# An 8-bit quantised feed-forward block: one clip bound instead of two, one more rounding on ScalarE, and the spread of the output range moved between the transposes

## The edit

Three edits, all in the quantised block. No other instruction of any engine changes, and the queues of POOL and SP are the same.

1. **Input clip.** The lower bound is dropped: the only bound kept is an upper one, and it is applied after ROUNDER has been taken off, in the same DVE instruction, straight into `UQ`, for both blocks. ACT's subtraction for block 0 and DVE's for block 1 go. The three small instructions for the bounds become one on ACT (`q_zero`: minus the minimum times the inverse step, plus ROUNDER) and one on DVE.
2. **Inner rounding.** `ON_DVE` holds one tile instead of two: ACT rounds five of the six tiles, DVE one.
3. **Output range.** PE waits for `or_ready` and spreads the range after the second pair of token tiles instead of after the fifth.

```diff
-        ON_DVE = (1, 4)
+        ON_DVE = (1,)
...
             act.wait_ge(S["q_stats"], 6)
+            nc.scalar.activation(qs[:, 26:27], qs[:, 17:18], ACT.Identity, scale=qs[:, 23:24], bias=cst[:, 1:2]).then_inc(S["q_zero"], 1)
             for c in range(2):
...
-            act.wait_ge(S["q_clip"], 1)
-            nc.scalar.activation(UQ[:, 0, :], UR[:, 0, :], ACT.Identity, bias=qs[:, 62:63]).then_inc(S["q_ui"], 1)
             act.wait_ge(S["padded"], 6)
...
                 last.then_inc(S["oq_turned"], 1)
-            pe.wait_ge(S["or_ready"], 1)
-            spread(bank[3], 40, 2)
+                if n == 1:
+                    pe.wait_ge(S["or_ready"], 1)
+                    spread(bank[3], 40, 2)
...
             st.add(v.tensor_scalar(qs[:, 50:56], qs[:, 50:56], qs[:, 22:23], None, ALU.mult))
-            limits(16, 23, 26, 27)
+            dve.wait_ge(S["q_zero"], 1)
+            st.add(v.tensor_scalar(qs[:, 27:28], qs[:, 26:27], -(ROUNDER + 255.0), -1.0, ALU.add, ALU.mult))
             dve.wait_ge(S["q1_scaled"], 3)
             v.tensor_scalar(q1[:, 3:KH, :], qw1[:, 3:KH, :], ROUNDER + 127.0, -ROUNDER, ALU.min, ALU.add).then_inc(S["q1_ready"], 1)
 
+            st.wait()
+            dve.wait_ge(S["padded"], 6)
             for c, n, _x in blocks:
                 dve.wait_ge(S["q_u"], c + 1)
-                v.tensor_scalar(UR[0:n, c, :], UR[0:n, c, :], qs[0:n, 26:27], qs[0:n, 27:28], ALU.max, ALU.min).then_inc(S["q_clip"], 1)
-            dve.wait_ge(S["q_clip"], 2)
-            dve.wait_ge(S["padded"], 6)
-            v.tensor_scalar(UQ[0:DB, 1, :], UR[0:DB, 1, :], -ROUNDER, None, ALU.add).then_inc(S["q_ui"], 1)
+                v.tensor_scalar(UQ[0:n, c, :], UR[0:n, c, :], -ROUNDER, qs[0:n, 27:28], ALU.add, ALU.min).then_inc(S["q_ui"], 1)
...
             rounded(ON_DVE[0])
             for m in range(KH):
-                if m == 3:
-                    rounded(ON_DVE[1])
                 if m in ON_DVE:
```

More of the change, by code:

```diff
@@ L408, in build @@
             ld_q ld_small outw_scaled
-            q_sqrt q_csb q_stats ranges_all q_u q_clip q_ui q1_scaled q1_ready q1_turned q1_out rstd_ready q2_ready q2_turned q2_out
+            q_sqrt q_csb q_stats ranges_all q_u q_zero q_ui q1_scaled q1_ready q1_turned q1_out rstd_ready q2_ready q2_turned q2_out
             hq_mm hg_ready ham_ready hs_ready hr_ready hi_ready ot_mm ot_read ot_ready or_ready
```

## The program it belongs to

```
cs  = 2 ** round_ln(...)                       # a power of two per input feature
xq  = fq_act_asym(x / cs)                      # input, asymmetric 8 bits
h   = gelu(xq @ fq_weight(w1 * cs).T + b1)     # 192 -> 768
hq  = fq_act_sym(h)                            # inner, symmetric 8 bits
out = fq_act_asym(hq @ fq_weight(w2).T + b2)   # 768 -> 192, output, asymmetric 8 bits

def fq_act_asym(x):
    xmin, xmax = minimum(x.min(), 0), maximum(x.max(), 0)
    scale = maximum((xmax - xmin) / 255, EPS)
    zp = round(-xmin / scale)
    q = clip(round(x / scale) + zp, 0, 255)
    return (q - zp) * scale
def fq_act_sym(x):
    scale = maximum(abs(x).max() / 127, EPS)
    return clip(round(x / scale), -128, 127) * scale
```

## Baseline

| | |
|---|---|
| median of 3 runs | 735.29 us (730.75 to 736.48) |
| the profiled execution | 732.9 us, span 730.9 us, mean granted TensorE clock 0.934 |
| PE busy | 633.8 us (87%) |
| DVE, ACT, POOL busy | 490.0, 383.2, 277.1 us |
| the stretch of the block that is changed | about 262 to 317 us of the span |

### Its profile

The page is one execution under the profiler, slowest core; times in us unless marked ns, Lnnn a source line. Parts: engine busy times, 40 slices in busy tenths (PEclk is TensorE's granted clock), DMA queues, the critical chain, the costliest instruction groups (busy, mean ns, idle before and its releaser), DMA issues.

```text
span 730.9 us, 13424 instructions
## 1 busy us (share of the span) xinstructions
PE 633.8 (87%) x4912; PEld 566.1 (77%) x4912; DVE 490.0 (67%) x1269; ACT 383.2 (52%) x875; POOL 277.1 (38%) x292
## 2 busy tenths in 40 slices
PE   3759898899899556568999999989999999999993
PEld 3659775569898432357888888979999999999993
DVE  3668688674604877657777785488587768677761
ACT  1349876873433466455665643442255656556540
POOL 5340525344301415042323353001244756666633
PEclk9959999999999756679999999999999999999997
DMA  6600000215000580300000110103095876768733
GB/s 181 120 1 5 1 1 1 98 50 147 1 0 1 148 150 0 120 0 5 4 4 4 25 72 2 48 1 120 19 320 153 250 234 198 261 177 254 200 95 69
DMA packets 27585, 64.67 MB, mean 88 GB/s; under 512 B 5951, under 2 KB 19152, under 8 KB 25184
## 3 DMA queue, kind: packets, MB, share of 16 engines
q0 software_dynamic: 12640, 46.90, 21.8%
q1 hardware_dynamic: 13116, 16.04, 8.3%
q10 hardware_dynamic: 1764, 0.88, 0.5%
HBM read 58.55 MB, written 5.74 MB: 88 GB/s over the span
## 4 chain that ended last, share of the span: by engine, by line
PE 46%; DVE 6%; issue 2%; ACT 2%; POOL 1%; DMA 0%; POOLq 0%; DVEq 0%; ACTq 0%
PE bank L1949 11%; PE bank L1909 4%; PE bank L1912 4%; PE bank L1913 4%; PE bank L1910 4%; PE bank L1911 4%; PE bank L1818 2%; PE bank L1754 2%; PE bank L1797 2%; DVE amx L2559 1%; PE bank L1774 1%; PE bank L1804 1%; PE bank L1716 1%; PE bank L1780 1%; DVE big L2565 1%
## 5 line engine op out<-in xcount | busy, mean ns | idle before, releaser
L2655 DVE TENSOR_SCALAR big<-bank 128x256 f32<-128x256 f32 (+1 forms) x126 | 52.3, 415 | 52.9 <-PE bank L1913 52.6
L1328 ACT ACTIVATE big<-bank 128x256 f32<-128x256 f32 (+1 forms) x126 | 47.5, 379 | 48.9 <-PE bank L1913 48.9
L811 POOL TENSOR_TENSOR big<-big,arc 128x423 f32<-128x423 f32 (+1 forms) x48 | 37.8, 814 | 73.6 <-DVE arc L2579 73.6
L837 POOL DMA_INDIRECT total<-big,goal x32 | 54.1, 1692 | 23.9 <-issue 17.5
L1909 PE MATMUL bank<-x_lead,w_lead 128*128 128x256 f32 x192 | 56.4, 294 | 0.0
L1912 PE MATMUL bank<-x_both,w_lead 128*128 128x256 f32 x192 | 54.4, 283 | 0.0
L1913 PE MATMUL bank<-x_both,w_rest 128*128 128x256 f32 x192 | 54.1, 282 | 0.0
L1911 PE MATMUL bank<-x_lead,w_rest 128*128 128x256 f32 x192 | 54.1, 282 | 0.0
L1910 PE MATMUL bank<-x_rest,w_lead 128*128 128x256 f32 x192 | 54.0, 281 | 0.0
L2666 DVE SCALAR_TENSOR_TENSOR big<-big 128x256 f32<-128x256 f32 (+1 forms) x126 | 50.4, 412 | 0.0
L844 POOL DMA_INDIRECT big<-x_rows,origin x32 | 34.0, 1061 | 33.9 <-DVE goal L2712 20.1
(11 more groups left out here) (542 smaller groups left out, 2022.9 us busy)
## 6 DMA issues: line engine op xcount, KB each, us to landing
big<-in_patches SPq DMA_DIRECT2D x2, 768.0 KB, 8.6
areg<-in_e_gate_up SPq DMA_DIRECT2D x1, 1536.0 KB, 6.5
shared_lead<-in_e_gate_up POOLq DMA_DIRECT2D x1, 1536.0 KB, 7.2
wreg<-in_ffn_w SPq DMA_DIRECT2D x1, 1152.0 KB
ffw_lead<-in_ffn_w POOLq DMA_DIRECT2D x1, 1152.0 KB, 7.8
out<-total SPq DMA_DIRECT2D x2, 423.0 KB
wreg<-in_in_w SPq DMA_DIRECT2D x2, 419.0 KB
wreg<-in_in_w SPq DMA_DIRECT2D x4, 209.5 KB
```

Of the source, the lines that this page charges most:

```text
L811: pool.tensor_tensor(o, o, arc[0:r, 18 * (b % 2) + 3 * g:18 * (b % 2) + 3 * g + q].unsqueeze(2).to_broadcast([r, q, L]), ALU.mult).then_in ...
L837: pool.indirect_dma_start(out=total, in_=YS[:, j % 2, q * D:(q + 1) * D], in_offset=None, out_offset=bass.IndirectOffsetOnAxis(ap=goal[:, ...
L1328: nc.scalar.activation(GS[:, n % 3, 0:w], bank[2 * (n % 2)][:, 0:w], ACT.Silu).then_inc(S["g_silu"], 1)
L2655: v.tensor_scalar(UM[:, n % 3, 0:w], bank[2 * (n % 2) + 1][:, 0:w], 10.0, -10.0, ALU.min, ALU.max).then_inc(S["u_clip"], 1)
```

## Expected

The compute chain bounds the kernel, not DMA; in the changed stretch engines wait on each other. Gains of 0.7 + 0 + 2.6 = 3.3 off 734.7 gave 731.4 us, range 727.5 to 735.5.

## Measured

Run time went down by 0.57%.

The changed kernel takes 729.21 us (median of 20 runs, 724.65 to 731.33), the kernel before 732.80 (20 runs, 728.92 to 736.92). The ratio is 0.9943, with a 95% interval of 0.9924 to 0.9963: 4.2 us off, by the interval 2.7 to 5.6 (the two medians lie 3.6 apart). Its profiled execution took 729.17, with a span of 727.4 against 730.9.

What follows compares the result with a forecast made beforehand.

Steps and rivals of the forecast that it cites:

- rival (b): DVE's new input clip is dearer, at ACT's 1.24; PE gains 0.2, sum 2.8, time 731.9; chance 0.07.
- seven slow pieces: PE's first layer: seven pieces at half clock, 0.62 each against ACT's 0.555, so the Gelus end nearly 0.8 earlier.
- The lower end: Input clip, end of the Gelus: if PE's clock came back sooner, ACT would be the bound and 0.45 left.
- rival (a): Output's transposes run at full clock: moving the spread gains 1.5 instead of 2.6, sum 2.2, time 732.5; chance 0.18.
- Rival (d): Second layer and next norm's turning: PE's clock comes back later, losing 3.9 against 3.3, time 735.3; chance 0.07.
- the attention starting later behind POOL's norm: Sign against the forecast, behind the block: norm and attention were to move earlier by the same 2.6.

Runs made afterwards that it cites:

- e6: Changed kernel with unread matmuls filling PE's idle times in the block, to keep its clock up; ratio to the kernel before 0.9906 (0.9877 to 0.9936).
- e8: Kernel before, with unread matmuls filling PE's idle times in the block; ratio 0.9973 (0.9950 to 0.9996).
- e9: Changed kernel with the inner rounding edit taken back (two tiles rounded on DVE); ratio to the kernel before 0.9936 (0.9911 to 0.9961).
- e2: Kernel before with only the inner rounding edit (five roundings on ACT); ratio 1.0017 (0.9992 to 1.0043).
- e1: Kernel before with only the input clip edit; ratio 0.9984 (0.9958 to 1.0011).
- e3: Kernel before with only the output range edit (the spread ahead of five tiles); ratio 0.9985 (0.9958 to 1.0012).
- e4: Changed kernel with the spread after the third pair of tiles instead of the second; ratio to the kernel before 0.9979 (0.9957 to 1.0000).
- e7: Changed kernel with unread matmuls in PE's idle times and the inner rounding edit taken back; ratio to the kernel before 0.9914 (0.9885 to 0.9942).
- e10: As e6, with more unread matmuls ahead of w1's turning and behind the output's first two transpose pairs; ratio to the kernel before 0.9883 (0.9856 to 0.9910).
- e5: Changed kernel with the spread after the first pair of tiles instead of the second; a single run, 728.04 us beside 732.97.

## Review

### Why the prediction was right

**Edit 1: 0.7 predicted (0.45 to 0.8), 0.88 measured** up to the end of the Gelus. The chain was as laid out: clip 0.80 (0.80 assumed, so rival (b) falls), DVE's second copy released by PE's last turned tile, PE idle for 0.65 ahead of the first layer (0.6), first layer 0.79 earlier against the step (0.8), first Gelu 0.46 earlier (0.45). The way from there to 0.88 was another than I had reckoned. The clock came back 2.5 into the first layer and not after seven slow pieces, and the Gelus took 10.12 instead of 10.54; I had put that case down as the one that leaves 0.45. All five kernels with the edit and without unread matmuls end the Gelus 18.09 to 18.34 after the step, the three without it 18.98 to 19.13; why the clock is back sooner with it stays open. **The lower end was wrong in kind.** I took full clock to leave 0.45 of the edit. e6 against e8 shows 1.24 to 1.44, because PE's slow turning of w1 is what the copies came to wait for, and it shrinks too: the wait of 0.36 ahead of DVE's second copy is gone in e6.

**Edit 2: 0, as predicted.** The last tile comes 0.87 later (0.94), no row of PE waits for it, and e9 without the edit reads its first sum no sooner. At full clock it costs 0.1 (up to 0.2 allowed).

The rule of the Trainium skill, page "ScalarE: Activation LUTs", section "Rules for kernel authors", which sends such additions to VectorE, agrees with the trace on which engine is the cheaper for a single one (1.25 against 0.80). What the dearer one would cost here was hidden behind PE (e2's 1.82 of waiting).

**Edit 3: 2.6 predicted, 2.59 measured.** PE's new wait was 0.67 where I had 0.85. ACT came to the third pair as late as reckoned:

```profile
302.33 0.65 ACT L1155 ACTIVATE big<-bank,cst,qs 128x384 f32<-128x384 f32 x1
```

It shows no wait on PE, so the five tiles behind the spread stayed covered. The other end, 1.5 at full clock (rival (a)), stays untested: no kernel with the spread behind the last tile had those transposes at full clock. Without matmuls between them the later ones ran at half clock even in e8 (the row from 295 to 300) and in e6 (0.50 from 297.6 to 300).

**The rest of the sum.** Rival (d), a clock that comes back later, happened in part: 0.48 was lost behind the norm and 1.5 at the gathered tile, a place that I had not named; 0.94 was won at the second layer. By one of the signs that I had named, the attention starting later behind POOL's norm, I was wrong in part: its first projection follows the norm by 6.98 as before, its second by 0.48 more. So 3.5 on the span against 3.3 forecast is near partly by luck. The time itself, 729.21 against 731.4, is off mostly by the level: I had put the kernel before at 734.7 from four executions, and its 20 runs have their median at 732.80. The interval of the ratio, 2.7 to 5.6 us, holds the sum of the edits without it. Whether they add up in time (e1, e2 and e3 give -1.2, +1.2 and -1.1, each within about 2) is left open by the times; only the timelines show it.

### What to carry to other kernels

Price an edit on a chain of hand-overs by who is late next, at both levels of PE's clock, and don't assume that full clock shrinks the gain: it may shrink the next wait as well. When edits are smaller than the scatter of the total, judge each by an interval that begins and ends within its own stretch, and let a table of how far one kernel is ahead, taken along the span, tell what else moved. Before a loss far from the edit is put down to it, look for the same loss in the profiles of other kernels. An instruction that costs more on another engine is free as long as the reader of its result waits for something else, and the idle time shown at that reader says by how much.

### What was not expected of the hardware

- Unedited code comes out differently from one profiled execution to the next. DVE's step is ready between 260.07 (e3) and 264.44 (e2) of the span, with no edit ahead of it. PE's clock is part of it: from 50 to 55 us it was granted 0.85 in e3 and 0.50 in e2. The second layer's first sum comes 6.76 to 8.13 after its start in kernels that leave its clock alone.
- Far behind the change the clock fell in some executions and not in others, and the idle time ahead of the fall doesn't tell which. An idle time of 1.26 at one gathered tile was followed by 0.58 granted over 4 us; before, one of 1.09 at the same tile was followed by 1.00:

```profile
528.76 0.30 PE L1932 MATMUL bank<-identw,big 128*128 128x128 f32 x1 [1.09 <-DMA big<-x_rows,origin]
```

In six of the twelve profiled executions the clock falls there, with 0.57 to 0.66 granted over the next 4 us (the changed kernel, e3, e4, e7, e9, e10), after idle times of 1.10 to 1.34. In the other six it stays at 1.00 (the kernel before, e1, e2, e5, e6, e8), after 1.09 to 1.37. All six with the fall have edit 3, but e5 and e6 have it too, so whether these 1.5 us belong to the change stays open.

- PE can be fully busy and stay at half clock, or come back from it on the same kind of work. Below are first the output's transposes in the kernel before, then the stretches at the end of the next norm's twelve transposes, besides which PE does nothing from 316.89 to 319.7, after an idle time of 11.91:

```profile
299.50:304.50 5.00, 5.00 (x16) 2.87 (x16) 1.45 (x7) 1.05 (x2) 0.00 (x0) 0.50 0.51 212
...
319.60:320.00 0.40, 0.11 (x1) 0.00 (x0) 0.40 (x1) 0.25 (x1) 0.00 (x0) 0.89 0.00 0
320.00:321.00 1.00, 0.78 (x6) 0.81 (x7) 0.83 (x3) 0.59 (x2) 0.00 (x0) 1.00 0.00 0
```

In the changed kernel the same twelve transposes, from 311.35 to 314.17, were followed by 0.50 from 314 to 315, and the clock came back during the first projections (0.62 from 315 to 316). With four and two unread matmuls behind the first two pairs, e10 runs all but the last of the output's remaining transposes at 1.00. The Trainium skill, page "TensorE: Matmul & The Clock Gate", section "Part 4: PE-mode transpose", says that the full clock doesn't engage for transposes, as they don't count as busy in the same way. The output's rows agree with it; the norm's in the kernel before don't, and those in the changed kernel leave it open.

- Matmuls that nobody reads made the kernel faster: e10 is at 0.9883 (up to 0.9910), the change alone at 0.9943 (from 0.9924).
